# A six-sublayer decoder on one core: the second experts of group 1 in dense form, the order of work written anew

## The chip, the core and the metric

The kernel runs on one core of one Trainium2 chip. The time is device microseconds (us) of one execution; the kernel before has a median of 403.69 us over three runs (398.89 to 404.37). Five engines take part: PE (TensorE, matmuls and transposes; it loads weights ahead, listed as PEld), DVE (VectorE), ACT (ScalarE), POOL (GpSimd, which also issues the indirect transfers) and SP, which issues the other transfers.

## What is computed

The reference takes 8 sequences of 128 tokens with 128 features and applies six sublayers, each followed by a residual sum and a layer norm over the features: self-attention with 16 heads (layer 1), cross-attention with 8 heads (layer 2), a mixture of 16 routed and 2 shared experts (layer 3), a selective-scan block with 16 states (layer 4), a second cross-attention (layer 5), and a mixture of 8 experts of which each token uses two (layer 6). The last one is what the change is about:

```python
probs = softmax(x @ wg.T)                        # (tokens, 8)
topk_w, topk_idx = top_k(probs, 2)
topk_w = topk_w / topk_w.sum(-1)
expert_w = sum(one_hot(topk_idx) * topk_w)       # (tokens, 8), two of them not zero
h1, h3 = einsum('th,eih->tei', x, w1), einsum('th,eih->tei', x, w3)   # 128 -> 256 per expert
y = einsum('tei,ehi->teh', silu(h1) * h3, w2)    # 256 -> 128 per expert
out = einsum('te,teh->th', expert_w, y)
```

## The kernel before, in words

The tokens are in two groups, `g` 0 and 1, of four sequences (512 tokens) each. All weights lie on the core; everything between the layers stays there too. Each layer of each group is cut into steps, and one hand-written list, `PLAN` (L331 to L374), says in which order steps of both groups and of different layers follow each other. Every engine walks the same list and does its own share of each step in that order, waiting on semaphores for the others. So an engine that waits in one step holds up everything that stands behind that step in its own queue, though it may belong to the other group. SP and POOL follow the list too.

Names of steps in `PLAN` (`item`, L312): in attention layers `s0a s0b s1a s1b` (scores and their maxima), `m0 m1` (maxima turned), `e0a ... e1b` (turned scores and their exponentials), `w0 w1` (weighted values), `t0 t1` (turned back to tokens), then `project` (sum and statistics) and `norm`. In layer 4 `b0 ... b7` are the drives (PE spreads a row over the partitions, `spread`, L817, DVE multiplies, L1240), `n0 ... n7` the scans (DVE, L1249), `c0 ... c7` the read-outs (PE spread, DVE product L1259, and on POOL the sum of it, `add_read`, L1535 to L1545, two additions from `c1` on). `finish` closes the layer, and `project4` (L835) multiplies its result on PE.

Layer 3 is dense: `block3` (L711) does 128 hidden columns at once for all 512 tokens: two 128x512 fp32 products on PE, silu on ACT, two DVE products (the second with the gates that a bf16 product spreads over the partitions), and one 128x512 fp32 product down to the output (`down`, L694). `gates3` and `gate_rows` make the table of gates and turn it.

Layer 6 is sorted, for both groups. `route` (L681, DVE L1127) finds the two experts of each token; `gates` (L1142) their weights; `place` (PE L727, DVE L1150) counts where each of the 1024 (token, expert) rows goes when they are ordered by expert in 15 tiles of 128 rows; `scatter` (POOL, L1575) writes the rows to memory with 8 indirect transfers; SP loads them back (`load_rows`, L1664). Then per tile: `x` turns four tiles at once, `u` (`expand`) multiplies a tile by its owner's 128x512 weights, ACT takes silu, DVE multiplies (L1175); `h` turns the result (PE L767, DVE copy L1181); `d` (`lower`) multiplies it by the owner's down weights (L775), ACT scales by the gate (L1409), and POOL writes the tile's rows back in token order with an indirect transfer (L1587). `collect` (SP, L1670) loads them, and DVE adds both rows of a token to the residual (L1183), takes statistics and normalizes. A tile holds one of three PSUM pairs from `u` until `d` is copied out.

Where a normalization needs a square root's reciprocal, POOL computes it (L1530).

Of the kernel before, what the change touches and what calls it, by code (L numbers as in the profile page):

```python
# [30 lines left out]
NG = 2  # L31
# [39 lines left out]
def decoder(nc, packed, rows, ik_row, ik_tok, taps_row, blank, x, ctx_t, v_ctx, sorted_x, sorted_y, out):  # L71
# [6 lines left out]
    with ExitStack() as stack:  # L78
# [107 lines left out]
        tile_silu = [silu[0][:, 0:F_I], silu[0][:, F_I:2 * F_I], silu[1][:, 0:F_I]]  # L186
        tile_hidden = [hidden[0][:, 0:F_I], hidden[0][:, F_I:2 * F_I], hidden[1][:, 0:F_I]]
        tile_hidden_t = [hidden[1][:, F_I:2 * F_I], hidden[2][:, 0:F_I], hidden[2][:, F_I:2 * F_I]]
# [88 lines left out]
        MOE = {3: (A_E, A_BLOCKS)}  # L277
# [63 lines left out]
        PLAN += item("e0a m1", 2, 0) + item("norm second_norm", 1, 1) + item("keys", 2, 1)
        PLAN += item("e0b e1a w0", 2, 0) + item("prepare", 2, 1) + item("t0 e1b", 2, 0) + item("s0a s0b", 2, 1)
        PLAN += item("w1", 2, 0) + item("s1a", 2, 1) + item("t1", 2, 0) + item("s1b m0", 2, 1)
        PLAN += item("taps", 4, 0) + item("project", 2, 0) + item("m1", 2, 1) + item("norm", 2, 0)
        PLAN += item("tables", 3, 0) + item("e0a e0b", 2, 1) + item("route", 3, 0) + item("w0", 2, 1)
# [76 lines left out]
        def route6_rank(g):  # L422
            return [s[2] for s in only("route", (6,))].index(g) + 1
# [49 lines left out]
        def _(pe):  # L473
# [237 lines left out]
            def block3(g, k):  # L711
# [7 lines left out]
                if k:  # L719
# [1053 lines left out]
```

## Time and profile before

| what | value |
|---|---|
| median of 3 runs | 403.69 us (398.89, 403.69, 404.37) |
| profiled execution | 403.3 us, of which the traced span is 401.3 us |
| PE busy | 313.1 us (78%), of it 50.9 us dummy products (`keep_busy`, L500) |
| DVE busy | 277.7 us (69%) |
| ACT busy | 162.8 us (41%) |
| POOL busy | 137.4 us (34%) |
| mean granted TensorE clock | 0.89 of 2.4 GHz |

The time outside the span is 2.0 us. The engines are busy in turn, so the totals bound nothing by themselves; the table of stretches below says which engine is full where.

### The profile page before, as it was taken

How to read it: one execution, taken by the hardware profiler on the slowest of the kernel's cores; microseconds unless marked ns; L12 is line 12 of the kernel's file. 1: busy time of each engine (PE TensorE's matmuls, PEld its weight loads, DVE VectorE, ACT ScalarE, POOL GpSimd, SP SyncE). 2: the span in 40 equal slices, each digit the busy share in tenths (PEclk: the TensorE clock that was granted, in tenths of full speed). 3: DMA queues.
4: the chain of work that ended last, by engine and by line, in shares of the span. 5: the costliest groups of instructions: out<-in, count | busy, mean ns of one | idle time of the engine just before them, and what ended most of it. 6: DMA issues, size and time to landing. Idle time of an engine off the chain costs nothing. (4 is left out here: it accounts for less than half of the span.)

```text
span 401.3 us, 5531 instructions
## 1 busy us (share of the span) xinstructions
PE 313.1 (78%) x1964; PEld 171.7 (43%) x1964; DVE 277.7 (69%) x616; ACT 162.8 (41%) x260; POOL 137.4 (34%) x120
## 2 busy tenths in 40 slices
PE   3579998889689785888787867958578898889940
PEld 2234555565464353333232433523355465455520
DVE  0959888877743558787999999998766166333364
ACT  2316554343244237646425631650312645343420
POOL 5220002325100030036874032885026055753551
PEclk9859999998979988899879879998686998999985
DMA  7930000420202000000000000000001300322113
GB/s 266 422 167 2 2 2 0 154 101 3 25 2 28 0 0 1 0 2 0 0 1 0 2 1 0 2 0 0 2 7 49 101 26 33 109 87 84 34 34 104
DMA packets 19178, 18.57 MB, mean 46 GB/s; under 512 B 9680, under 2 KB 16848, under 8 KB 18992
## 3 DMA queue, kind: packets, MB, share of 16 engines
q1 hardware_dynamic: 17680, 15.19, 11.8%
q0 software_dynamic: 1472, 3.03, 2.3%
q8 instruction: 16, 0.26, 0.3%
q14 instruction: 10, 0.08, 0.1%
HBM read 14.66 MB, written 5.55 MB: 50 GB/s over the span
## 5 line engine op out<-in xcount | busy, mean ns | idle before, releaser
L500 PE MATMUL psum<-ones_b 128*128 128x512 bf16 x168 | 50.9, 423 | 20.6 <-DVE k_heads L1240 7.7
L1530 POOL TENSOR_TENSOR rstd<-var_eps,half 128x4 f32<-128x4 f32 x14 | 16.1, 1150 | 135.8 <-DVE var_eps L1021 135.7
L981 DVE TENSOR_REDUCE neg_max<-psum 128x8 f32<-128x1024 f32 x32 | 38.6, 1220 | 8.5 <-PE psum L557 8.0
L1587 POOL DMA_INDIRECT sorted_y<-k_heads x30 | 29.1, 971 | 38.6 <-ACT k_heads L1409 33.9
L1175 DVE TENSOR_TENSOR hidden<-silu,psum 128x256 f32<-128x256 f32 x30 | 12.4, 420 | 37.7 <-ACT silu L1404 37.7
L1249 DVE TENSOR_TENSOR_SCAN k_heads<-decay,k_heads 128x1024 f32<-128x1024 f32 x16 | 37.4, 2338 | 0.9 <-DVE k_heads L1240 0.2
L500 PEld LDWEIGHTS psum<-ones_b 128*128 128x128 bf16 x168 | 15.6, 104 | 47.9 <-issue 10.9
L1540 POOL TENSOR_TENSOR h_tok<-q_heads 128x512 f32<-128x512 f32 x12 | 25.2, 2097 | 30.9 <-DVE q_heads L1259 30.5
L1543 POOL TENSOR_TENSOR x_res<-x_res,h_tok 128x512 f32<-128x512 f32 x12 | 24.7, 2055 | 0.9
L1469 ACT ACTIVATE decay<-att_t,neg_a 128x508 f32<-128x508 f32 x32 | 20.9, 711 | 8.4 <-DVE k_heads L1249 7.3
L1028 DVE TENSOR_SCALAR x_tok<-h_tok,mean_var,rstd 128x128 f32<-128x128 f32 x48 | 19.2, 462 | 7.4 <-POOL rstd L1530 7.4
L715 PE MATMUL psum<-x_t,pack_moe 128*128 128x512 f32 x40 | 21.6, 673 | 1.5 <-DVE k_heads L1240 1.5
L1371 ACT ACTIVATE probs<-psum 128x1024 f32<-128x1024 f32 x16 | 16.2, 1022 | 16.4 <-PE psum L584 12.7
L1259 DVE TENSOR_TENSOR q_heads<-psum,k_heads 128x1024 f32<-128x1024 f32 x16 | 19.5, 1220 | 4.5 <-PE psum L823 4.3
L823 PE MATMUL psum<-bc_parts,sel_b 96*128 96x512 bf16 x64 | 21.4, 419 | 0.0
L1404 ACT ACTIVATE silu<-psum 128x256 f32<-128x256 f32 x30 | 11.3, 385 | 24.3 <-PE psum L760 24.3
L1240 DVE TENSOR_TENSOR k_heads<-psum,x_pe 128x1024 f32<-128x1024 f32 x16 | 19.5, 1220 | 1.1 <-PE psum L823 0.7
L775 PEld LDWEIGHTS psum<-pack_moe,hidden 128*128 128x128 f32 x120 | 16.0, 191 | 7.2 <-issue 7.1
L1329 ACT COPY x_t<-psum 128x512 f32<-128x512 f32 x10 | 5.9, 585 | 32.7 <-PE psum L507 32.7
L1375 ACT ACTIVATE probs<-psum,ik_keys 128x512 f32<-128x512 f32 x16 | 9.9, 686 | 21.8 <-PE psum L584 21.8
L1582 POOL DMA_INDIRECT sorted_x<-q_heads,spots x16 | 15.6, 975 | 8.4 <-issue 4.8
L760 PE MATMUL psum<-pack_moe,x_pe 128*128 x32 | 16.5, 628 | 2.2 <-ACT k_heads L1409 1.1
(230 smaller groups left out, 681.4 us busy)
## 6 DMA issues: line engine op xcount, KB each, us to landing
pack_moe<-in_pack_moe SPq DMA_DIRECT2D x1, 3076.0 KB, 17.6
sorted_x<-in_blank SPq DMA_DIRECT2D x2, 975.0 KB, 8.0
k_heads<-sorted_x SPq DMA_DIRECT2D x4, 260.0 KB, 3.2
ctx_sb<-in_ctx_t SPq DMA_DIRECT2D x2, 512.0 KB, 9.2
q_heads<-sorted_y SPq DMA_DIRECT2D x4, 256.0 KB, 3.0
pack_moe<-in_pack_moe SPq DMA_DIRECT2D x1, 968.0 KB, 10.2
k_heads<-sorted_x SPq DMA_DIRECT2D x2, 455.0 KB, 5.2
rows_sb<-in_rows SPq DMA_DIRECT2D x1, 896.0 KB, 7.3
```

The source lines that it names most:

```text
L500: mm(dst[:, 0:T], ones_b[:, 0:128], ones_b[:, 0:T], start=True, stop=True)
L715: last = mm(dst[:, i, :], W[name][:, k * 128:(k + 1) * 128], x_t[g][:, :], start=True, stop=True)
L823: last = mm(dst[:, i, :], sel32_b[0:96, row:row + 1].broadcast_to([96, 128]), bc_parts[g][:, :], start=True, stop=True)
L981: v.tensor_reduce(by_quad[:, 2 * half:2 * half + 2, 0:4], pair_at(label).rearrange("p s (j k) -> p s j k", j=4), AX, ALU.max, negate=True) ...
L1028: last = v.tensor_scalar(dst[g][:, b, :], h_tok[g][:, b, :], mean_var[g][:, b, 0:1], rstd[g][:, b:b + 1], ALU.subtract, ALU.mult)
L1240: v.tensor_tensor(drive[g], slot[4], delta_u[g].unsqueeze(1).broadcast_to([128, NS, T]), ALU.mult).then_inc(b_used, 1)
L1249: v.tensor_tensor_scan(state[g].rearrange("p n l -> p (n l)"), decay[c % 2][:, :, :].rearrange("p n l -> p (n l)"), drive[g].rearrange("p ...
L1259: v.tensor_tensor(read[g][c % 2], slot[5], state[g], ALU.mult).then_inc(c_used, 1)
L1469: last = sc.activation(later[i], later[2], ACT.Exp, scale=neg_a[:, c * NS + i:c * NS + i + 1])
L1540: last = p.tensor_tensor(pair, read[g][c % 2][:, 0, :], read[g][c % 2][:, 1, :], ALU.add)
L1543: last = p.tensor_tensor(y_sum[g], y_sum[g], y_pair[g], ALU.add)
L1587: p.indirect_dma_start(sorted_y[g], bass.IndirectOffsetOnAxis(ap=rows_to[g][j], axis=0), rows_x[g][:, j, 0:D], None).then_inc(rows_stored[ ...
```

## The change

Group 0 keeps layer 6 as it was. Group 1 gets it in dense form: no `place`, `scatter`, tiles and `collect`, but `route` and `gates` of layer 3's form, `gate_rows`, and 16 blocks of 128 hidden columns (8 experts of 256), each one as `block6` below does it. The gate multiplies the input of the `w3` side: once per expert DVE forms `x_gated`, and there is no product with the gates behind silu. The tile buffers of group 0 move to tensors of its own that layers 2 to 5 have done with, so a wait of ACT's on layer 3 goes. SP fills one table of rows less. `PLAN` is new from the first line to the last.

```diff
-        tile_silu = [silu[0][:, 0:F_I], silu[0][:, F_I:2 * F_I], silu[1][:, 0:F_I]]
+        tile_silu = [k_ctx_heads[0][:, 0, 0:F_I], k_ctx_heads[0][:, 0, F_I:2 * F_I], k_ctx_heads[0][:, 1, 0:F_I]]
...
+        x_gated = flat(att[1][:, :, :]), att_t[1][:, :]
...
-        MOE = {3: (A_E, A_BLOCKS)}
+        MOE = {3: (A_E, A_BLOCKS), 6: (F_E, F_E * F_I // 128)}
+        SORTED = [("route", 6, 0), ("gates", 6, 0), ("project", 6, 0)]
...
+            def block6(g, k):
+                n, blocks, per = block_nth(6, g, k), MOE[6][1], F_I // 128
+                e, s = k // per, 4 + k % 2
+
+                def gate(e):
+                    s = e % 2
+                    mm(claim(s, ("gate", 6, g, e), x_gated_ready, e + 1), sel32_b[0:96, e:e + 1].broadcast_to([96, 128]),
+                       gate_parts[g][:, :], start=True, stop=True).then_inc(full[s], 1)
+
+                dst = claim(s, ("up", 6, g, k), hidden_ready, n + 1)
+                mm(dst[:, 0, :], up_weights(e, 0, k % per), x_t[g][:, :], start=True, stop=True)
+                if k == 0:
+                    pe.wait_ge(gate_parts_ready, gate_rank(6, g))
+                    gate(0)
+                if k % per == 0:
+                    if e + 1 < F_E:
+                        gate(e + 1)
+                    pe.wait_ge(x_gated_ready, e + 1)
+                mm(dst[:, 1, :], up_weights(e, 1, k % per), x_gated[e % 2],
+                   start=True, stop=True).then_inc(full[s], 1)
+                if k:
+                    down(6, g, k - 1, W["w2"])
+                if k == blocks - 1:
+                    down(6, g, k, W["w2"])
...
+            def block6(g, k):
...
+                if k == 0:
+                    gate_x(0)
+                if k % per == 0 and k // per + 1 < F_E:
+                    gate_x(k // per + 1)
+                dve.wait_ge(silu_ready, n + 1)
+                dve.wait_ge(full[4 + k % 2], nth["up", 6, g, k])
+                if n >= 3:
+                    dve.wait_ge(hidden_used, n - 2)
+                v.tensor_tensor(hidden[n % 3][:, :], silu[n % 2][:, :], slot[4 + k % 2][:, 1, :], ALU.mult
+                                ).then_inc(hidden_ready, 1)
...
             def expand(g, j):
-                if tile_rank("expand", g, j) == 1:
-                    act.wait_ge(hidden_used, NG * A_BLOCKS)
...
-            for g in groups:
-                sp.dma_start(sorted_x[g], blank).then_inc(prefilled, 16)
+            sp.dma_start(sorted_x[0], blank).then_inc(prefilled, 16)
```

Of the list, the places that the prediction speaks of. First the beginning and the passage from layer 2 to layer 4, old (-) and new (+):

```diff
-        PLAN = item("prepare s0a s0b s1a m0 s1b s2a e0a", 1, 0) + item("prepare", 1, 1) + item("e0b", 1, 0)
...
-        PLAN += item("gates", 3, 0) + item("e1a e1b t0 w1", 2, 1) + item("gate_rows 0", 3, 0)
-        PLAN += item("delta_weights", 4, 0) + item("1 2 3 4", 3, 0) + item("t1", 2, 1)
-        PLAN += item("finish project norm", 3, 0) + item("project", 2, 1) + item("mamba_in", 4, 0)
-        PLAN += item("norm", 2, 1) + item("route", 3, 1) + item("keys", 5, 0) + item("gates", 3, 1)
-        PLAN += item("mamba_dt", 4, 0) + item("gate_rows", 3, 1) + item("mamba_ln", 4, 0) + item("0", 3, 1)
-        PLAN += item("keys", 5, 1) + item("1", 3, 1) + item("b0 n0 b1 c0 n1", 4, 0) + item("2 3", 3, 1)
+        PLAN = item("prepare s0a s0b", 1, 0) + item("keys", 2, 0) + item("m0 s1a s1b e0a s2a m1 e0b", 1, 0)
...
+        PLAN += item("gate_rows", 3, 0) + item("t1", 2, 1) + item("0 1 2", 3, 0) + item("project", 2, 1)
+        PLAN += item("3 4 finish", 3, 0) + item("norm", 2, 1) + item("project", 3, 0) + item("route", 3, 1)
+        PLAN += item("norm", 3, 0) + item("gates", 3, 1) + item("mamba_in", 4, 0) + item("gate_rows 0", 3, 1)
+        PLAN += item("mamba_dt mamba_ln", 4, 0) + item("1", 3, 1) + item("b0 mamba_z n0 b1 c0 n1", 4, 0)
```

Then from the end of group 0's layer 5 on:

```diff
-        PLAN += item("w1 t1", 5, 0) + item("c5 b6 n6 b7", 4, 1) + item("project", 5, 0)
-        PLAN += item("mamba_z c6", 4, 1) + item("norm", 5, 0) + item("n7 c7 finish", 4, 1)
-        PLAN += item("route", 6, 0) + item("project", 4, 1) + item("gates", 6, 0) + item("norm", 4, 1)
-        PLAN += item("place", 6, 0) + item("prepare s0a s0b s1a m0 s1b e0a e0b m1 w0 e1a", 5, 1)
-        PLAN += item("scatter", 6, 0) + item("t0 e1b", 5, 1) + item("x0", 6, 0) + item("w1", 5, 1)
-        PLAN += item("u0 u1 u2 x1 h0 h1 h2", 6, 0) + item("t1", 5, 1) + item("d0", 6, 0)
-        PLAN += item("project", 5, 1) + item("d1 d2 u3 u4 u5 h3", 6, 0) + item("norm", 5, 1)
...
+        PLAN += item("b3", 4, 1) + item("t0", 5, 0) + item("c2 n3", 4, 1) + item("w1 t1 project", 5, 0)
+        PLAN += item("c3", 4, 1) + item("norm", 5, 0) + item("b4", 4, 1)
+        PLAN += item("route gates place scatter", 6, 0) + item("n4 c4 b5 n5 c5 b6 mamba_z n6 b7 c6", 4, 1)
+        PLAN += item("x0", 6, 0) + item("n7 c7", 4, 1) + item("u0 u1 u2 x1 h0 d0", 6, 0) + item("finish", 4, 1)
+        PLAN += item("h1 h2", 6, 0) + item("project", 4, 1) + item("d1 d2 u3", 6, 0) + item("norm", 4, 1)
+        PLAN += item("u4", 6, 0) + item("prepare", 5, 1) + item("h3 h4 d3 d4", 6, 0) + item("s0a s0b", 5, 1)
+        PLAN += item("u5 u6 u7 x2 h5 h6 h7", 6, 0) + item("m0", 5, 1) + item("d5 d6 d7", 6, 0)
+        PLAN += item("s1a e0a s1b e0b m1 w0 e1a e1b", 5, 1) + item("u8 u9 u10", 6, 0) + item("t0 w1", 5, 1)
+        PLAN += item("h8 h9", 6, 0) + item("t1", 5, 1) + item("h10 d8 d9", 6, 0) + item("project", 5, 1)
+        PLAN += item("x3 u11 u12 d10 h11 h12 d11", 6, 0) + item("norm", 5, 1) + item("d12", 6, 0)
+        PLAN += item("route gates", 6, 1) + item("u13 u14", 6, 0) + item("gate_rows", 6, 1)
+        PLAN += item("h13 h14 d13 d14", 6, 0) + item("0 1 2 3", 6, 1) + item("collect", 6, 0)
+        PLAN += item("4 5 6 7 8 9 10 11 12 13", 6, 1) + item("project", 6, 0) + item("14 15 finish", 6, 1)
+        PLAN += item("norm", 6, 0) + item("project norm", 6, 1)
```

## Rows read from the trace of the kernel before

**Rows 1.** The page's first part: busy time of each engine, share of the span.

```profile
PE 313.1 (78%) x1964; PEld 171.7 (43%) x1964; DVE 277.7 (69%) x616; ACT 162.8 (41%) x260; POOL 137.4 (34%) x120
```

**Rows 2.** Stretches: from:to, length, busy of each engine, PEclk, DMA share, GB/s.

```profile
30.00:109.90 79.90, 71.21 (x752) 43.77 (x751) 65.47 (x162) 36.66 (x51) 13.66 (x13) 0.97 0.13 36
109.90:167.10 57.20, 46.93 (x225) 25.16 (x223) 31.67 (x112) 25.54 (x38) 4.83 (x6) 0.86 0.05 5
167.10:235.80 68.70, 52.21 (x184) 22.09 (x184) 62.63 (x75) 32.97 (x42) 33.27 (x16) 0.92 0.00 1
235.80:296.60 60.80, 45.46 (x294) 23.43 (x293) 53.74 (x89) 20.54 (x32) 27.00 (x14) 0.86 0.00 1
296.60:328.60 32.00, 28.73 (x218) 18.12 (x218) 17.23 (x51) 14.27 (x27) 11.79 (x12) 0.84 0.19 53
328.60:386.40 57.80, 50.69 (x242) 30.75 (x240) 23.68 (x82) 25.53 (x61) 31.96 (x34) 0.97 0.21 65
```

**Rows 3.** Chain that ended last: start, length, what, in order of time.

```profile
308.12 3.99 DMA sorted_x<-q_heads,spots
312.12 2.83 DMA k_heads<-sorted_x
...
386.04 0.38 ACT k_heads L1409
```

**Rows 4.** Timeline of DVE: start, length, line; in brackets idle before.

```profile
28.26 0.75 DVE L934 TENSOR_SCALAR k_t<-psum,pack_first 128x512 f32<-128x512 f32 x1 [3.96 <-PE psum L635]
...
115.17 0.22 DVE L1112 TENSOR_REDUCE gate_sum<-gate_exp 128x4 f32<-128x64 f32 x1
...
117.10 0.23 DVE L1125 TENSOR_TENSOR gates<-logits,gates 128x64 bf16<-128x64 f32 x1
...
151.60 0.23 DVE L1080 COPY logits<-psum 128x64 f32<-128x64 f32 x1 [3.16 <-PE psum L690]
...
167.11 1.22 DVE L1240 TENSOR_TENSOR k_heads<-psum,x_pe 128x1024 f32<-128x1024 f32 x1
...
277.35 1.22 DVE L1259 TENSOR_TENSOR q_heads<-psum,k_heads 128x1024 f32<-128x1024 f32 x1 [1.73 <-PE psum L823]
...
292.06 0.69 DVE L1044 TENSOR_TENSOR h_tok<-psum,x_tok 128x512 f32<-128x512 f32 x1 [3.03 <-PE psum L514]
...
327.52 1.11 DVE L1028 TENSOR_SCALAR x_tok<-h_tok,mean_var,rstd 128x128 f32<-128x128 f32 x4
...
331.53 0.19 DVE L1080 COPY logits<-psum 128x32 f32<-128x32 f32 x1 [2.24 <-PE psum L690]
...
335.23 0.22 DVE L1166 TENSOR_REDUCE spots<-spot_picked 128x8 uint32<-128x64 f32 x1
...
394.67 0.87 DVE L1016 BATCH_NORM_STATS2 stats<-h_tok 128x6 f32<-128x128 f32 x4
```

**Rows 5.** Timeline of PE: one block of layer 3 and the next one's start.

```profile
125.18 1.88 PE L715 MATMUL psum<-x_t,pack_moe 128*128 128x512 f32 x4
...
127.12 1.02 PE L701 MATMUL psum<-hidden,pack_moe 128*128 128x512 f32 x2
127.98 1.88 PE L715 MATMUL psum<-x_t,pack_moe 128*128 128x512 f32 x4
```

**Rows 6.** Groups by line in 328.6:386.4: busy, mean ns, idle before.

```profile
L1175 DVE TENSOR_TENSOR hidden<-silu,psum 128x256 f32<-128x256 f32 x24 | 10.1, 421 | 30.6 <-ACT silu L1404 30.6
```

**Rows 7.** Timeline of POOL: read-out sums, then the first and last of eight scatters.

```profile
258.81 3.27 POOL L1540 TENSOR_TENSOR h_tok<-q_heads 128x512 f32<-128x512 f32 x1
262.16 1.27 POOL L1543 TENSOR_TENSOR x_res<-x_res,h_tok 128x512 f32<-128x512 f32 x1
...
299.02 1.22 POOL L1582 DMA_INDIRECT sorted_x<-q_heads,spots  x1 [3.58 <-DVE spots L1166]
...
308.12 0.96 POOL L1582 DMA_INDIRECT sorted_x<-q_heads,spots  x1 [0.30 <-issue]
```

**Rows 8.** Groups by line, whole span, DVE in the scan layer.

```profile
L1249 DVE TENSOR_TENSOR_SCAN k_heads<-decay,k_heads 128x1024 f32<-128x1024 f32 x16 | 37.4, 2338 | 0.9 <-DVE k_heads L1240 0.2
```

More of the change, by code:

```diff
@@ L341, in decoder @@
[L341 to L345, printed above, removed]
@@ new lines, in decoder @@
+        PLAN += item("s1b m0", 2, 0) + item("project", 1, 1) + item("e0a e0b m1", 2, 0) + item("taps", 4, 0)
+        PLAN += item("e1a w0 e1b", 2, 0) + item("norm", 1, 1) + item("t0 w1", 2, 0) + item("second_norm", 1, 1)
+        PLAN += item("prepare", 2, 1) + item("t1", 2, 0) + item("s0a s0b", 2, 1) + item("project", 2, 0)
+        PLAN += item("m0 s1a", 2, 1) + item("norm", 2, 0) + item("s1b e0a", 2, 1) + item("route", 3, 0)
+        PLAN += item("e0b m1", 2, 1) + item("gates", 3, 0) + item("w0 e1a e1b t0 w1", 2, 1)
@@ L422, in route6_rank, with spread_gates_rank, up_weights @@
         def route6_rank(g):
-            return [s[2] for s in only("route", (6,))].index(g) + 1
+            return 1
+        def spread_gates_rank(layer, g):
+            return [step for step in only("gates") if step[:3] not in SORTED].index(("gates", layer, g, 0)) + 1
+        def up_weights(e, side, c):
+            at_ = 2 * F_I * e + F_I * side + 128 * c
+            return W["w13"][:, at_:at_ + 128]
         def place_rank(g):
@@ L887, in _ @@
                     read_out(g, n)
-                elif step == "project" and layer in MOE:
+                elif step == "project" and layer in MOE and (step, layer, g) not in SORTED:
                     moe_to_tok(layer, g)
@@ L1085, in logits_top, with route @@
                 then(last)
-            def route3(g):
-                layer, experts = 3, EXPERTS[3]
+            def route(layer, g):
+                experts = EXPERTS[layer]
                 lg = logits[:, :, 0:experts]
@@ L1207, in block3, with gate_x @@
                                     ).then_inc(hidden_ready, 1)
+            def block6(g, k):
+                n, per = block_nth(6, g, k), F_I // 128
+                def gate_x(e):
+                    s = e % 2
+                    dve.wait_ge(full[s], nth["gate", 6, g, e])
+                    v.tensor_tensor(x_gated[e % 2], x_t[g][:, :], slot[s], ALU.mult
+                                    ).then_inc(x_gated_ready, 1)
+                if k == 0:
[8 more added lines that the diff above has]
+                                ).then_inc(hidden_ready, 1)
             def mamba_in(g):
@@ L1286, in _ @@
                 elif step == "route":
[L1287 removed]
+                    if (step, layer, g) in SORTED:
+                        route6(g)
+                    else:
+                        route(layer, g)
                 elif step == "gates":
[L1289 removed]
+                    if (step, layer, g) in SORTED:
+                        gates6(g)
+                    else:
+                        gates_of(layer, g)
                 elif step == "block":
[L1291 removed]
+                    (block3 if layer == 3 else block6)(g, n)
                 elif step == "place":
@@ L1297, in _ @@
                     turn_h(g, n)
-                elif step == "project" and layer == 6:
+                elif (step, layer, g) in SORTED:
                     collect(g)
@@ L1487, in _ @@
                     copy_x_t(layer, g)
-                    if layer == 6:
+                    if (step, layer, g) in SORTED:
                         number_rows(g)
```

70 lines of the change are left out of this document (31 added, 39 removed).

## The prediction

> **What bounds the kernel now.** The order of reading was: the busy totals, a cut of the span into stretches, the chain that ended last, and then the timelines of single engines where two steps meet. The totals [rows 1] show PE at 78% and DVE at 69%, so no engine bounds the whole. The stretches [rows 2] show who is full where. From 30 to 110 us (layers 1 and 2) PE is busy 71.2 of 79.9 us. From 110 to 167 (layer 3 and the way into the scans) nobody is full: PE 46.9 and DVE 31.7 of 57.2. In both scan stretches DVE is the limit, 62.6 of 68.7 and 53.7 of 60.8, while PE has room though much of it is dummy work. From 296.6 on, where group 1's layer 5 and then the tiles of layer 6 run, PE is busy 28.7 of 32.0 and 50.7 of 57.8. The chain [rows 3] adds the passages where no engine works: the last scatter of group 0 takes 3.99 us to land, the load of the sorted rows 2.83 us, and at the end, after the last tile's copy on ACT at 386.4, the statistics of group 1 start only at 394.67 [rows 4]. So the tail is a PE stretch of 24 tiles, then 14.9 us of store, load, sum and norm.
>
> **The end: from group 1's norm of layer 5 to the last instruction.** Before, this norm ends at 328.63 [rows 4], and the rest takes 401.3 - 328.6 = 72.7 us. After, only two or three tiles of group 0 are left there, and group 1's dense experts follow.
> The way in: 2.9 us from the norm to the copy of the logits (331.53, the same steps as now); then route and gates, of which the gates alone took 117.33 - 115.17 = 2.2 us in layer 3 [rows 4]. I put route at about as much, and turning the gates, copying them, spreading them and the first x_gated (one DVE product of a 128x512 PSUM tile, 0.69) at 2.0: together 9.1 us (7.5 to 11). PE has the last tiles and the gate-free side of block 0 to do in it.
> The blocks: layer 3's block has the same three fp32 products and one bf16 product, and the same silu and DVE work behind it; one starts 127.98 - 125.18 = 2.80 us after the other with PE never idle [rows 5]. A block in layer 6 spreads a gate only every second time; with about 0.86 for an fp32 product and 0.21 for a spread (3 x 0.86 + 0.21 = 2.80), the 47 products and 6 spreads that are left come to 41.7 us, and behind the last one silu and product stand bare for about 0.6: 42.3. DVE has 24 products of 0.69 beside it (16.6 us), so it is not the limit. The rows that this replaces, per tile: 57.8 us held 24 tiles and some 3.6 us of route and place, 2.26 us a tile [rows 2]; 15 tiles are 34 us, so dense costs PE more, not less.
> The way out: copy, turn, add about 2.0, then statistics to the end as now, 401.3 - 394.67 = 6.6. No scatter, no lower, no collect stands in it; group 0's own collect has more than 30 us of blocks over it. POOL loses 23 indirect transfers, which nothing but the chain's passages above waited for.
> Sum: 9.1 + 42.3 + 2.0 + 6.6 = 60.0 against 72.7: **-12.7** (-16 to -8).
>
> **Group 1's layer 5.** Before it takes 32.0 us at a granted clock of 0.84, with six expands inside [rows 2]. After, expands u5 to u12 and the rest of tiles 3 to 11 lie inside: about 4.5 tiles more, at 2.26 us 10 us of PE. Against this, PE idled 3.3 us and lost about 28.7 x 0.16 = 4.6 us to the lower clock, and a fuller PE gets both back in part. +10 - 8 = **+2** (-2 to +6).
>
> **The scan stretch of group 1.** Here work is moved to where DVE is full, so nearly all of it counts. Route, gates and place of group 0 stood in the wait for project4 or behind the norm; now only one drive (1.22) stands between the norm of layer 5 and them. Bare on DVE: the 2.9 us chain less that drive, 1.7; and the short operations themselves, which group 1 did in 335.45 - 331.53 = 3.9 us from the copy of the logits to the spots [rows 4].
> Then POOL: its queue has the eight scatters ahead of the sums of c4, c5 and c6. Eight issues took 309.08 - 299.02 = 10.1 us, and a sum 3.27 + 1.27 = 4.5 [rows 7]. DVE may not do c6 before the sum of c4 is done, and not finish before that of c6. From the spots on, POOL has c4 summed at 10.1 + 4.5 = 14.6, c5 at 19.1, c6 at 23.6. DVE alone, with scans of 2.34 [rows 8] and drives and read-outs of 1.22, would reach finish at 18.4. So finish comes 5.2 us late. Within this delay fit the first three tiles' DVE work (operations of 0.42 on 128x256 [rows 6]), the sorted rows' way (10.1 - 1.0 + 3.99 + 2.83 = 16.0, x0 then c7's spread behind it on PE), and silu's table.
> Back come: the wait for project4, whose dummy products can now run ahead of the result (3.03 us idle before 292.06, of which I count 2.9), the 1.73 us of idle at 277.35 behind mamba_z's products, and about 1.0 of norm that POOL stretched [rows 4].
> Sum: 1.7 + 3.9 + 5.2 - 2.9 - 1.7 - 1.0 = **+5.2** (0 to +12).
> What the trace cannot show is a scatter beside scans: both came after the last of them. Its nearest rows are the sums of the read-outs, 1.27 us free and 3.27 with a scan over them [rows 7]. So the scatter takes between 10.1 and, with three scans of about 2 us in the way, 16 us; I take 10.1, the rows of the scatter itself.
> The Trainium skill speaks against this place (SBUF — State Buffer, Who interferes with whom): a VectorE instruction with two SBUF inputs holds up a GpSimd instruction that reads SBUF until it is through. The stretched sums agree with it (3.27 against 1.27, one scan); whether an indirect transfer's issue counts as such a read, no run here shows. By the rule, read that way, the stretch would cost what the third rival below says.
>
> **Layers 1 to 4 up to there.** The list is new here too, and no work is added. Two passages can be priced. (a) Layer 2 of group 1 is closed within layer 3 of group 0, and route of group 1 runs before group 0's norm; the 3.16 us for which DVE waited at 151.60 then fall into a filled stretch, and PE no longer waits for the gates. But the same steps now stand before the norm of layer 3, which starts the scan layer about 5 us later. Walking both, the first drive, now at 167.11 [rows 4], comes about 1.4 us earlier. (b) keys of layer 2 move into the beginning, where DVE stands 3.96 us at 28.26: about 2 us of DVE and 3.5 of PE come out of the full stretch, but the first maxima's turn waits for them. I give it -1.6. Together **-3**, between -8 (the 8.7 us that PE idles from 30 to 110 is about all there is) and +3.
>
> **The small edits.** The shared tile buffers and the ACT wait on layer 3 cost nothing (that layer is long done), and the fill that goes stands on SP's queue with nothing late behind it.
>
> **Sum:** -12.7 + 2 + 5.2 - 3 = -8.5 us. The profiled execution took 403.3 (span 401.3), which gives 394.8 us; it stands 0.4 below the median of the runs shown, so the same sum holds against either.
>
> **Rivals.**
> 1. *The new list is better in layers 1 to 4 than my walk.* For it: PE idles 10.3 us and DVE 25.5 from 110 to 167 [rows 2]. Against: the chains there are long, and I find no step taken out of them. At -8 instead of -3: 389.8.
> 2. *The gain is eaten.* The list's beginning gives nothing and group 1's layer 5, full of tiles, takes its upper price: -12.7 + 6 + 5.2 + 0 = -1.5, 401.8. For it: dense costs PE more columns than tiles; against: PE's idle and its low clock in that stretch.
> 3. *POOL becomes the bound of the scans (slower).* Place: POOL's queue between the sums of c3 and c4. Price: three scans each hold an issue for 2 us, so the scatter takes 16, and two of the three sums behind it are held at both additions (6.4 instead of 4.5): finish comes 6 + 3.8 = 9.8 us later still, 404.6. It decides from 8.5 us of such delay on. For it: the stretched sums [rows 7]; against: an issue near 0.96 at both ends of the eight, though never beside a scan.
> 4. *The dense form does not run at the pace of layer 3,* since each expert's x_gated is late: 8 times about 1 us, 402.8. Against: the spread for the next expert is issued a whole expert ahead.
>
> **How the numbers follow.** Chances: forecast 0.47, first rival 0.18, second 0.17, third 0.11, fourth 0.07. Low end 386, between the first rival and the sum of the lower ends; high end 405, which takes in rivals 2 and 4 and the third; about 2 in 10 lie outside. A change of under 2% (8 us) can hardly be told from none in this kernel. The forecast lies almost on that line, so a little over half of it and all but a rest of rival 1 are faster by over 2%: 0.46. Slower by over 2% needs rival 3 with the upper ends of others: 0.10. Within 2%: 0.44.
>
> **What would show it.** In the changed profile: blocks of layer 6 at 2.6 to 2.8 us with PE full; norm of layer 5, group 1, about 4 us later than 328.6; from it to the end about 60 us; scatters of 0.96 within the scans and c6 and finish waiting for POOL; the first drive near 164 to 166. The forecast is wrong if scatters are over 1.5 us each, if a block takes over 3 us, or if the first drive comes before 162 or after 170.

## The result and the profile after

The changed kernel took **406.7 us** (median of 4, 406.3 to 407.5) against 404.0 for the kernel before in the same comparison: ratio 1.0123, interval 1.0069 to 1.0177. That is about 1% slower, clear of noise though under 2%, where 394.8 was forecast with 386 to 405 as the range. Ratios here and below compare fast runs alone, those within 1.5% of a kernel's fastest, so they can differ from the ratio of two medians. The profiled execution has a span of 405.2 us against 401.3.

The busy totals of the changed kernel, the page's first part, answer to [rows 1]:

```profile
PE 332.1 (82%) x1933; PEld 173.7 (43%) x1933; DVE 281.1 (69%) x602; ACT 162.5 (40%) x245; POOL 113.5 (28%) x97
```

PE has 19 us more to do and POOL 24 us less. Where the time went is read from five marks on DVE's timeline. The numbers in this table are starts; those of before that [rows 4] do not hold are from the same view of its trace.

| mark | before | after | moved by | the stretch up to it |
|---|---|---|---|---|
| first drive, group 0 | 167.11 | 166.85 | -0.3 | -0.3 |
| first scan of group 1 | 230.27 | 232.69 | +2.4 | +2.7 |
| group 1's norm of layer 4 | 295.47 | 309.57 | +14.1 | +11.7 |
| group 1's norm of layer 5 | 327.52 | 341.01 | +13.5 | -0.6 |
| last norm | 397.29 | 401.85 | +4.6 | -8.9 |
| end of the span | 401.3 | 405.2 | +3.9 | -0.7 |

Each column is one execution. The same beginning of the list stands in nine other runs of this study, and there the first scan of group 1 starts between 230.7 and 233.9; a move of 2 us at one mark is not told from chance by this table alone.

The stretches of the changed kernel, cut at the last four marks (from:to, length, busy time of PE, PEld, DVE, ACT and POOL, PEclk, DMA share, GB/s):

```profile
232.70:309.60 76.90, 58.92 (x327) 29.85 (x328) 61.19 (x104) 27.22 (x45) 36.28 (x24) 0.78 0.08 21
309.60:341.00 31.40, 29.83 (x251) 18.84 (x249) 18.66 (x49) 17.21 (x34) 10.42 (x11) 1.00 0.06 20
341.00:401.85 60.85, 53.31 (x151) 24.75 (x150) 28.20 (x84) 16.23 (x28) 6.50 (x7) 0.96 0.06 19
```

And the same cut of the kernel before, which differs from that of [rows 2]:

```profile
230.30:295.50 65.20, 47.23 (x301) 24.06 (x299) 58.11 (x91) 20.54 (x32) 31.16 (x16) 0.87 0.00 1
295.50:327.50 32.00, 28.36 (x214) 17.79 (x214) 17.23 (x50) 13.71 (x26) 11.00 (x11) 0.84 0.18 51
327.50:397.30 69.80, 52.02 (x248) 31.53 (x247) 31.37 (x115) 26.48 (x63) 36.80 (x39) 0.92 0.22 69
```

The end became 9 us shorter, layer 5 of group 1 cost nothing though it holds more tiles (PE 29.8 of 31.4 us, clock 1.00 instead of 0.84), and the scan stretch of group 1 took 11.7 us more. In it, POOL's timeline answers to [rows 7] (start, length, line; in brackets the idle time before):

```profile
275.39 2.80 POOL L1642 DMA_INDIRECT sorted_x<-q_heads,spots  x1 [8.54 <-DVE spots L1202]
278.49 0.96 POOL L1642 DMA_INDIRECT sorted_x<-q_heads,spots  x1 [0.30 <-issue]
279.75 2.94 POOL L1642 DMA_INDIRECT sorted_x<-q_heads,spots  x1 [0.30 <-issue]
283.00 0.96 POOL L1642 DMA_INDIRECT sorted_x<-q_heads,spots  x1 [0.31 <-issue]
284.26 0.95 POOL L1642 DMA_INDIRECT sorted_x<-q_heads,spots  x1 [0.30 <-issue]
285.52 1.94 POOL L1642 DMA_INDIRECT sorted_x<-q_heads,spots  x1 [0.30 <-issue]
...
289.03 0.95 POOL L1642 DMA_INDIRECT sorted_x<-q_heads,spots  x1 [0.30 <-issue]
290.00 1.28 POOL L1600 TENSOR_TENSOR h_tok<-q_heads 128x512 f32<-128x512 f32 x1
...
294.05 3.27 POOL L1603 TENSOR_TENSOR x_res<-x_res,h_tok 128x512 f32<-128x512 f32 x1
...
298.75 1.27 POOL L1603 TENSOR_TENSOR x_res<-x_res,h_tok 128x512 f32<-128x512 f32 x1
```

DVE's timeline beside it:

```profile
274.88 2.28 DVE L1305 TENSOR_TENSOR_SCAN k_heads<-decay,k_heads 128x1024 f32<-128x1024 f32 x1
...
279.64 2.29 DVE L1305 TENSOR_TENSOR_SCAN k_heads<-decay,k_heads 128x1024 f32<-128x1024 f32 x1
...
284.41 2.29 DVE L1305 TENSOR_TENSOR_SCAN k_heads<-decay,k_heads 128x1024 f32<-128x1024 f32 x1
288.44 1.22 DVE L1296 TENSOR_TENSOR k_heads<-psum,x_pe 128x1024 f32<-128x1024 f32 x1 [1.74 <-PE psum L856]
292.71 1.23 DVE L1315 TENSOR_TENSOR q_heads<-psum,k_heads 128x1024 f32<-128x1024 f32 x1 [3.05 <-POOL x_res L1603]
...
297.41 1.23 DVE L1315 TENSOR_TENSOR q_heads<-psum,k_heads 128x1024 f32<-128x1024 f32 x1 [1.15 <-POOL x_res L1603]
...
301.50 0.74 DVE L1321 SCALAR_TENSOR_TENSOR q_t<-k_t,pack_mamba,x_res 128x512 f32<-128x512 f32 x1
...
306.19 0.69 DVE L1077 TENSOR_TENSOR h_tok<-psum,x_tok 128x512 f32<-128x512 f32 x1 [1.95 <-PE psum L522]
```

The reader is to see two things. First, every scatter issue that begins inside a scan lasts until 0.8 to 1.0 us after that scan's end (275.39 + 2.80 = 278.19, the scan ends at 277.16), and the others take 0.95 or 0.96. Eight issues last 14.6 us instead of 10.1. Second, the sums of c4, c5 and c6 stand behind them, from 290.00 to 300.02, and DVE waits for these at c6 (3.05) and c7 (1.15). At c7 PE is close behind POOL: its spread for c7 is done at 297.23, the sum of c5 at 297.32, and in six other runs with x0 in its place PE is the later one (DVE then waits 1.34 to 1.64 us for it).

### The profile page after: what moved, and what is told of

The parts are those of the page before. It is cut to its first block and busy times, and to the rows that moved or that the text cites. A ratio compares the mean times of both kernels' runs of the same rounds, so it can differ in the third digit from the quotient of the medians.

```text
span 405.2 us, 5334 instructions
## 1 busy us (share of the span) xinstructions
PE 332.1 (82%) x1933; PEld 173.7 (43%) x1933; DVE 281.1 (69%) x602; ACT 162.5 (40%) x245; POOL 113.5 (28%) x97
## 5 line engine op out<-in xcount | busy, mean ns | idle before, releaser
L1014 DVE TENSOR_REDUCE neg_max<-psum 128x8 f32<-128x1024 f32 x32 | 38.3, 1218 | 10.1 <-PE psum L565 9.8
L508 PEld LDWEIGHTS psum<-ones_b 128*128 128x128 bf16 x168 | 15.9, 105 | 45.0 <-issue 12.4
L1481 ACT ACTIVATE silu<-psum 128x512 f32<-128x512 f32 x26 | 15.5, 597 | 47.6 <-PE psum L753 33.2
L1600 POOL TENSOR_TENSOR h_tok<-q_heads 128x512 f32<-128x512 f32 x12 | 21.2, 1768 | 31.2 <-DVE q_heads L1315 30.8
L709 PE MATMUL psum<-hidden,pack_moe 128*128 128x512 f32 x52 | 27.0, 601 | 1.6 <-DVE hidden L1242 1.3
L1262 DVE TENSOR_TENSOR hidden<-silu,psum 128x512 f32<-128x512 f32 x16 | 11.0, 688 | 19.1 <-ACT silu L1481 19.1
L1647 POOL DMA_INDIRECT sorted_y<-k_heads x15 | 14.8, 987 | 33.3 <-ACT k_heads L1469 30.7
L856 PE MATMUL psum<-bc_parts,sel_b 96*128 96x512 bf16 x64 | 24.1, 466 | 0.0
L1603 POOL TENSOR_TENSOR x_res<-x_res,h_tok 128x512 f32<-128x512 f32 x12 | 19.4, 1616 | 0.9
L723 PE MATMUL psum<-x_t,pack_moe 128*128 128x512 f32 x40 | 18.8, 597 | 0.0
L515 PE MATMUL psum<-pack_first,x_tok 128*128 128x128 f32 x40 | 9.4, 331 | 9.8 <-DVE x_tok L1061 9.7
L745 PE MATMUL psum<-x_t,pack_moe 128*128 128x512 f32 x32 | 16.9, 610 | 0.0
L826 PE MATMUL psum<-padded,v_space 128*128 128x512 f32 x32 | 15.5, 629 | 1.4 <-issue 0.7
```

Of the source, the lines that this page charges most:

```text
L508: mm(dst[:, 0:T], ones_b[:, 0:128], ones_b[:, 0:T], start=True, stop=True)
L709: mm(slot[3], w[:, k * 128:(k + 1) * 128], hidden[n % 3][:, :], start=k == 0, stop=k == blocks - 1).then_inc(hidden_used, 1)
L745: mm(dst[:, 0, :], up_weights(e, 0, k % per), x_t[g][:, :], start=True, stop=True)
L856: last = mm(dst[:, i, :], sel32_b[0:96, row:row + 1].broadcast_to([96, 128]), bc_parts[g][:, :], start=True, stop=True)
L1014: v.tensor_reduce(by_quad[:, 2 * half:2 * half + 2, 0:4], pair_at(label).rearrange("p s (j k) -> p s j k", j=4), AX, ALU.max, negate=True) ...
L1600: last = p.tensor_tensor(pair, read[g][c % 2][:, 0, :], read[g][c % 2][:, 1, :], ALU.add)
```

## Experiments

Ratios are to the kernel before, run beside each; the changed kernel stands at 1.0123.

**1. The scatter off POOL.** The edit:

```diff
-                        p.indirect_dma_start(sorted_x[g], row_at(g, i, b), numbered[g][:, b, i, :], None
-                                             ).then_inc(scattered[g], 16)
...
+                for b in range(G):
+                    sp.dma_start(sorted_x[g][b * 256:(b + 1) * 256, :].rearrange("(i p) d -> p i d", p=128),
+                                 numbered[g][:, b, :, :]).then_inc(scattered[g], 16)
```

> The changed kernel with the eight scatters of group 0 taken off POOL: the numbered rows are stored by four plain stores on SP's queue instead, so the rows reach the tiles unsorted (left out: the sorting; the amount of work stays). Theory A (the scatter in POOL's queue holds the sums of c4 to c6 and, through its landing, x0): the last norm of layer 4 starts 7 to 10 us earlier than the 309.6 us of the changed kernel, and the whole takes 396 to 400 us instead of 406.7. Rival B (layers 1 to 4 of the new list lost the gain): 404 or more, the norm within 2 us of where it was. Rival C (the dense blocks and PE's columns eat the gain): the norm comes earlier, but at least half of that is lost again behind it, 403 or more.

Measured: 0.9949 (0.9890 to 1.0008), 7 us less than the changed kernel by the ratios, 5.8 by the spans (399.4 against 405.2). Its stretches, cut at the same marks:

```profile
232.30:303.90 71.60, 58.30 (x327) 29.31 (x327) 60.95 (x104) 27.11 (x45) 27.76 (x16) 0.79 0.08 23
303.90:335.30 31.40, 29.79 (x251) 18.78 (x249) 18.66 (x49) 17.20 (x34) 10.37 (x11) 1.00 0.06 20
335.30:396.10 60.80, 53.27 (x152) 24.75 (x150) 28.24 (x85) 16.23 (x28) 6.54 (x7) 0.96 0.06 19
```

Only the scan stretch changed, by 5.3 us (6.3 from the scan behind the spots, n4, to the norm; the steps ahead of it, whose code is the same, took 1.1 more in this execution); what it gives is kept to the last instruction. Theory A holds, with a size below its 7 to 10: the stretch is still 6.4 us longer than before, without any scatter on POOL. The rivals are out as the cause of these 5 to 7 us.

**2. The first tiles out of the scans.** The scatter stays; the rest goes behind the norm.

```diff
-        PLAN += item("x0", 6, 0) + item("n7 c7", 4, 1) + item("u0 u1 u2 x1 h0 d0", 6, 0) + item("finish", 4, 1)
-        PLAN += item("h1 h2", 6, 0) + item("project", 4, 1) + item("d1 d2 u3", 6, 0) + item("norm", 4, 1)
+        PLAN += item("n7 c7 finish project norm", 4, 1)
+        PLAN += item("x0 u0 u1 u2 x1 h0 h1 h2 d0 d1 d2 u3", 6, 0)
```

> The changed kernel with the scatter where it is, but x0 and the first four tiles behind group 1's norm of layer 4 instead of between its last scans and that norm. If the sums queued behind the scatter hold the scans (theory A1), the norm starts 0 to 3 us earlier than 309.6, and the whole takes 409 to 414, since some 7 us of tile work lose their cover. If it is x0 and the tiles, on PE and DVE, that hold c7 and finish (theory A2), the norm starts 6 to 9 us earlier, and the whole takes 403 to 407.

Measured: 1.0242 (1.0186 to 1.0297), 412.8 us, within the range of A1. The norm starts at 310.15, 0.6 us later where A1 has 0 to 3 earlier, and A2 6 to 9. So it is A1. DVE's timeline of this kernel shows the waits for the sums bare, at c6, c7 and finish:

```profile
293.43 1.23 DVE L1315 TENSOR_TENSOR q_heads<-psum,k_heads 128x1024 f32<-128x1024 f32 x1 [4.75 <-POOL x_res L1603]
...
298.13 1.23 DVE L1315 TENSOR_TENSOR q_heads<-psum,k_heads 128x1024 f32<-128x1024 f32 x1 [1.15 <-POOL x_res L1603]
300.75 0.75 DVE L1321 SCALAR_TENSOR_TENSOR q_t<-k_t,pack_mamba,x_res 128x512 f32<-128x512 f32 x1 [1.40 <-POOL x_res L1603]
```

**3. The old front.** The old list up to group 0's norm of layer 4, in two cuts; the seams are:

```diff
 old_front, behind the old list's item("project", 4, 0):
+        PLAN += item("n0 c0", 4, 1) + item("norm", 4, 0)
 old_front2, at the same place:
+        PLAN += item("norm", 4, 0) + item("n0 c0", 4, 1)
```

> The changed kernel with the old list up to the norm of group 0 behind layer 4, and the new list from there on. If the new front is worth nothing (theory A: the first drive came 0.3 us earlier with it), 405 to 409 us. If the new front lost time (rival B), 398 to 403. If it gained the 3 us that the forecast gave it, 409 to 411.

> The changed kernel with the old list up to the sum of group 0 behind layer 4, and the new list from group 0's norm of layer 4 on (the first transplant met the new list one scan later, and DVE stood still at the seam). Ratios go to the kernel before; the changed kernel stood at 1.012 and the straight stores at 0.995. If the old front is 2 us ahead at that norm, as the sum's statistics of the first transplant were (228.1 against 230.3 us), the ratio is 1.005 to 1.009. If the fronts are equal, 1.010 to 1.015. If the new front gains the 3 us of the forecast, 1.018 to 1.021.

Measured: 1.0212 (1.0158 to 1.0266) and 1.0122 (1.0039 to 1.0205). The first met the new list one scan too late: DVE idled 3.60 us behind the norm (in the second cut it does not), so it tells of the seam and not of the front. The second equals the changed kernel: in the whole the new front is worth nothing, with some 3 us either way not excluded. By the marks the old front is ahead at the first scan of group 1 (230.50 against 232.69) and level at the second (244.86 against 244.85), with DVE waiting 0.97 and 1.82 us for PE between them. So an earlier first scan is not yet time won.

**4. Two orders at the end.**

```diff
-        PLAN += item("h13 h14 d13 d14", 6, 0) + item("0 1 2 3", 6, 1) + item("collect", 6, 0)
-        PLAN += item("4 5 6 7 8 9 10 11 12 13", 6, 1) + item("project", 6, 0) + item("14 15 finish", 6, 1)
-        PLAN += item("norm", 6, 0) + item("project norm", 6, 1)
+        PLAN += item("h13 h14", 6, 0) + item("spread", 6, 1) + item("d13 d14", 6, 0) + item("0 1 2 3", 6, 1)
+        PLAN += item("collect", 6, 0) + item("4 5 6", 6, 1) + item("project", 6, 0) + item("7 8 9", 6, 1)
+        PLAN += item("norm", 6, 0) + item("10 11 12 13 14 15 finish", 6, 1)
+        PLAN += item("project norm", 6, 1)
```

(`spread` is the first two gate spreads on PE and the first two x_gated on DVE.)

> The changed kernel with two edits behind group 1's norm of layer 5: the first two gate spreads and their products stand ahead of d13 and d14 instead of behind block 0's first product, and group 0's sum, statistics and norm stand behind blocks 6 and 9 instead of 13 and 15. If PE's order at the way in costs 1.5 to 3 us and DVE's order at the way out 1.2 us, 402.5 to 404 us. If PE makes the same columns later anyway (rival C), 406 or more.

Measured: 1.0077 (1.0025 to 1.0128), 1.9 us below the changed kernel; from the norm of layer 5 to the last norm 58.6 us instead of 60.8. The median, 405.8, lies between the two cases. All 2.2 us came at the way in: the first gated product starts 10.0 us behind the norm's end instead of 12.3, and the order at the way out gave nothing (44.1 us from that product to the last sum in both). In the changed kernel PE's timeline shows the first gate spread 3.6 us behind the copy's end at 349.64, with d13, d14 and block 0's first product ahead of it:

```profile
351.84 1.53 PE L745 MATMUL psum<-x_t,pack_moe 128*128 128x512 f32 x2
353.21 0.60 PE L741 MATMUL psum<-gate_parts,sel_b 96*128 96x512 bf16 x2
354.37 1.12 PE L753 MATMUL psum<-att,pack_moe 128*128 128x512 f32 x2 [0.57 <-DVE att L1251]
```

In this one the spread runs at once, and the first gated product follows the first up product without a gap:

```profile
350.31 0.60 PE L738 MATMUL psum<-gate_parts,sel_b 96*128 96x512 bf16 x2
...
351.82 1.12 PE L751 MATMUL psum<-x_t,pack_moe 128*128 128x512 f32 x2
352.78 1.02 PE L756 MATMUL psum<-att,pack_moe 128*128 128x512 f32 x2
```

**5. The sums on PE.** Group 1's read-outs c4 to c7 are added up by PE with the unit matrix in PSUM; the list has y4 to y7 for it, and x0 and the tiles stand behind finish.

```diff
+                for i in range(2):
+                    last = mm(slot[3], ident, read[g][c % 2][:, i, :], start=c == 4 and i == 0, stop=c == 7 and i == 1)
+                last.then_inc(full[3] if c == 7 else y_sum_ready, 1)
```

> The changed kernel, scatter in its place, but the sums of group 1's last four read-outs are made by PE (products with the unit matrix, added up in PSUM) in place of dummy products, and x0 and the first tiles stand behind finish. Theory A (POOL's queue, scatter then sums, is what the last scans wait for): the waits of 3.05 and 1.15 us ahead of c6 and c7 go, the last scan starts 4 us earlier than 293.97, the norm behind layer 4 at 303 to 305 instead of 309.6, ratio 0.996 to 1.003. Rival (PE at its low clock, or the scatter's hold on DVE itself, sets the pace): the last scan within 1.5 us of where it was, ratio 1.008 or more.

Measured: 1.0116 (1.0025 to 1.0207). The waits for POOL are gone and the last scan starts 2.4 us earlier, between the two expectations, with DVE waiting for PE instead (1.25 us ahead of b7, 1.81 ahead of c7). The ratio is in the rival's range: the norm comes later all the same. DVE's timeline:

```profile
291.56 2.29 DVE L1317 TENSOR_TENSOR_SCAN k_heads<-decay,k_heads 128x1024 f32<-128x1024 f32 x1
295.65 1.23 DVE L1327 TENSOR_TENSOR q_heads<-psum,k_heads 128x1024 f32<-128x1024 f32 x1 [1.81 <-PE psum L857]
...
304.52 0.17 DVE L1066 TENSOR_SCALAR var_eps<-mean_var 128x4 f32<-128x4 f32 x1
...
310.75 0.42 DVE L1223 TENSOR_TENSOR ctx_sb<-k_ctx_heads,psum 128x256 f32<-128x256 f32 x1 [2.66 <-ACT k_ctx_heads L1481]
311.09 1.11 DVE L1073 TENSOR_SCALAR x_tok<-h_tok,mean_var,rstd 128x128 f32<-128x128 f32 x4
```

The sum ahead of the norm comes 3.7 us earlier (302.47 against 306.19) and the variance is there at 304.7, but the norm starts at 311.09: my new order put the steps of u0 to u3 ahead of it on DVE. What POOL's queue had cost was not saved in this order.

**6. Dense on the old list.** The old list, with only group 1's layer 6 dense.

```diff
-        PLAN += item("d5", 6, 0) + item("place", 6, 1) + item("u6", 6, 0) + item("scatter", 6, 1)
+        PLAN += item("d5", 6, 0) + item("gate_rows", 6, 1) + item("u6", 6, 0)
...
+        PLAN += item("h13 h14 d13 d14", 6, 0) + item("0 1 2 3 4 5 6", 6, 1) + item("collect", 6, 0)
+        PLAN += item("7 8 9 10 11 12 13", 6, 1) + item("project", 6, 0) + item("14 15 finish", 6, 1)
```

> The kernel before with one edit: group 1's experts dense, and only what layer 6 of group 1 needs written anew in the list; scatter, tiles and all before stay where they were. If the dense form itself gains at the end what the forecast sums up (its way out 14.9 us shorter, blocks costing what tiles cost), 392 to 397 us. If the gain needs the tiles moved forward, because 15 tiles of group 0 and 16 blocks are too much PE behind the scatter's old place, 400 to 408.

Measured: 1.0197 (1.0095 to 1.0298), median 410.9, the second case and above its 400 to 408. Up to the norm of layer 5 it is the kernel before; from there to the last norm it takes 77.8 us instead of 69.8:

```profile
326.80:404.60 77.80, 67.30 (x217) 33.11 (x216) 34.27 (x100) 22.65 (x45) 14.72 (x16) 0.96 0.07 23
```

PE is busy 67.3 us in it against 52.0. The dense form alone costs 8 us, and the shorter way out is in that already. The new list makes this stretch 17 us shorter (60.85) by putting nearly all tiles of group 0 ahead of it, and pays for that in the scans.

**7. No dummy products where PE is full.** They are left out of group 1's turns of x behind the norms of layers 4 and 5, and of its two kinds of turns in layer 5; the trace has 20 fewer of them.

```diff
-                keep_busy(dst, {2: 0, 3: 0, 4: 6, 5: 8, 6: 4}[layer])
+                keep_busy(dst, {2: 0, 3: 0, 4: 6, 5: 8 * (1 - g), 6: 4 * (1 - g)}[layer])
-                keep_busy(dst, 2 if layer == 5 else 0)
+                keep_busy(dst, 2 if layer == 5 and g == 0 else 0)
```

> The changed kernel without the dummy products of group 1 from the norm of layer 4 on (21 of 512 columns ahead of x_t of layers 5 and 6 and of layer 5's turns, 4.9 us of PE by the trace). If PE is full there and they cost what they take, 2 to 4 us less, ratio 1.002 to 1.007. If they only fill waits, ratio 1.010 to 1.014; if the clock falls without them, more.

> The kernel before without the same dummy products. If they cost only where PE is full (28.7 of 32.0 us busy there before, at a clock of 0.84, against 29.5 of 31.1 at 1.00 in the changed kernel), ratio 0.998 to 1.004. If they cost what they take anywhere, 0.990 to 0.995.

Measured on the changed kernel: 1.0025 (0.9989 to 1.0062), and by the marks 2.7 us less behind the norm of layer 4 (layer 5 30.65 us instead of 31.4, from there to the last norm 59.0 instead of 60.8), the first case. The whole does not show it as clearly: the medians are 406.4 and 406.7, and the profiled execution has the same span as the changed kernel's (405.2), since the stretches ahead, whose code is the same, ended 2.7 us later in it. On the kernel before there is no verdict: five of six executions took 406.8 to 410.8 us at a mean granted clock of 0.864 to 0.876, and one 399.4 at 0.897, where 23 executions of the kernel before have 0.886 to 0.901. That fits none of the expectations. In the profiled one of the five, group 1's layer 5 takes 34.7 us at a clock of 0.70 instead of 32.0 at 0.84; that the missing dummies do this is not shown, as the sixth execution stands against it.

**8. Finish ahead of the tiles.** One step moved.

```diff
-item("u0 u1 u2 x1 h0 d0", 6, 0) + item("finish", 4, 1)
+item("finish", 4, 1) + item("u0 u1 u2 x1 h0 d0", 6, 0)
```

> The changed kernel with one step moved: group 1's finish stands ahead of u0, u1 and u2 of group 0 instead of behind them and d0. If DVE's order holds finish back (it ran at 301.5 us, 2.9 us after the last read-out, with three tile products and a copy in between), h_tok's sum comes 1.5 to 3 us earlier and the ratio falls from 1.012 to 1.005 to 1.009. If the last sum on POOL and then PE's order ahead of project4 (u0 to u2, h0, d0) set it, nothing moves: 1.010 or more.

Measured: 1.0116 (1.0089 to 1.0144): nothing, so the place of finish among the tiles on DVE is not what costs. Finish now starts at once behind POOL's last sum, but the sum ahead of the norm follows POOL's by 8.0 us instead of 6.2, with DVE waiting 2.74 us for PE: what stands ahead of project4 on PE sets it.

**9. Several edits together.** The edits of 4, 5 and 7 and of the old front, and in best1, best2, best3 and best4 also

```diff
-item("c3", 4, 1) + item("norm", 5, 0) + item("b4", 4, 1)
+item("c3 mamba_z", 4, 1) + item("norm", 5, 0) + item("b4", 4, 1)
```

and, in best2, best3 and best4, group 1's norm of layer 4 right behind u0, u1, u2, h0 and d0. In best2 and best3 the tiles within group 1's layer 5 are put in a new order as well, in threes. The expectations say which kernel has which edits.

> The changed kernel with the old front as in the second transplant, the sums on PE, the z products of group 1 ahead of group 0's norm of layer 5 instead of among the last scans, and the two edits of the end. If the parts add up (2 from the front, 5 to 6 from the sums, 1.7 from the z products, 2 from the end), ratio 0.982 to 0.990. If they hide behind each other, 0.995 or more.

> The changed kernel with five edits together: sums of the last read-outs on PE, z products ahead of group 0's norm of layer 5, group 1's norm of layer 4 and its x_t ahead of all but the first tile's steps (in the first combined kernel the norm waited from 300.9 to 306.1 us behind tile work on DVE), the two edits of the end, no dummy products in group 1's layers 5 and 6. If the wait behind the tiles was bare, norm of layer 4 at 300 to 303 us, ratio 0.975 to 0.988. If PE's columns behind x0 are the bound, so that tiles put off come back later, 0.993 to 1.003.

> As the kernel with the five edits, with the old front up to group 0's sum behind layer 4. The fronts measured equal (1.0122 against 1.0123), so within 0.4% of it.

> The changed kernel with the two edits of the end and without the dummy products of group 1 from the norm of layer 4 on. If both cost PE time (1.9 and 2.7 us by the traces of the single runs), they add up: ratio 0.998 to 1.003. If they take from the same idle time: 1.004 to 1.008.

> As the kernel without dummies and with the edits of the end, and besides the sums of the last read-outs on PE, the z products earlier, and group 1's norm of layer 4 ahead of all but the first tile's steps; layer 5's order left as it is. If POOL's queue is the rest of the loss, ratio 0.985 to 0.993. If PE's columns behind x0 take it back, 0.998 to 1.004.

Measured, in this order: 1.0098 (1.0055 to 1.0142), 1.0203 (1.0147 to 1.0258), 1.0291 (1.0227 to 1.0355), 1.0007 (0.9960 to 1.0055) and 1.0051 (1.0011 to 1.0091). In best1 the parts hide behind each other. best2 is outside both its cases, best3 is 0.9% above it where 0.4% was the most expected, and best4 is just above its second case. In best2 the norm of layer 4 came at 304.06, 1 us past what was expected, but layer 5 behind it took 42.3 us instead of 31.4, with PE busy 34.5 of it instead of 29.8. Tile steps had moved behind the norm, and PE idled 7.7 us where it had idled 1.6; that the tiles in threes wait on each other is the likely reason and was not tested alone. In best4, with the old order there, the scan stretch is 69.8 us, layer 5 35.1 and the end 57.9. In best5 the end's order and the dummies add up by its ratio, though its 12 executions scatter (400.3 to 407.8). No kernel of the study is faster than the one before beyond its interval. Of those that sort, best5 has the lowest ratio and best4 the lower median (403.3 against 404.8, the kernel before 403.2), so these two are not told apart, and both are within 1% of it.

## Why the prediction was wrong

The span was forecast 8.5 us shorter and came out 3.9 longer, 12.4 apart. The scan stretch makes up 6.5 of it, layers 1 to 4 5.4, the end 3.1, and group 1's layer 5 takes 2.6 off. The third rival's mechanism showed, in the place it named: scans held three of the eight issues, which is also one of the signs that the prediction gave for being wrong (over 1.5 us each). Its price did not: POOL was through its queue 25.5 us behind the spots (300.02 - 274.50), where the forecast has 23.6 and the rival, 9.8 later, 33.4. That the whole came out near the rival's 404.6 is chance, since most of the miss lies in other terms.

- **The scan stretch, +5.2, came out at +11.7.** Three steps are told apart. *"I take 10.1, the rows of the scatter itself"* was wrong: 14.6, next to the 16 of the other bound, and begun 0.9 behind the spots. The three sums behind it gave most of that back, 10.0 us instead of 13.5, since only one of their six additions met a scan (3.27 at 294.05). Finish could start at 300.02, when the last sum was done, and started at 301.50 behind three tile products and a copy (experiment 8: moving it ahead of them gained nothing); from the spots at 274.50 DVE's own pace of 18.4 us gives 292.9, so finish came 8.6 us late where 5.2 stood in the sum. The pace itself was right: without the scatter on POOL, c7 ended 18.3 us behind the spots' place. *The "come back" terms* (2.9 + 1.7 + 1.0) brought some 3.9, 2.2 and 1.7 of the first two and nothing of the third. From the start of finish to the sum ahead of the norm DVE took 6.9 us before and takes 4.7 now, 2.2 less; the products of project4 need the result of finish, and DVE still waits 1.95 us for them. The wait at the z products costs nothing any more: here DVE waits 1.74 us (eight products in 4.53 us, begun at a clock of 0.50), but c6 behind them waits for POOL all the same, 4.37 to 4.76 us in the runs where that wait is under 0.5. And POOL still stretches a norm, 3.24 us here and 3.14 before. *The added operations* were right: 1.98 of wait and 3.9 of route, gates and place against 1.7 and 3.9. These steps come to 8.6 - 3.9 + 5.9 = 10.6. Besides, group 0's norm of layer 4 (2.05 us) left the stretch for the one ahead of it, four waits for PE in layer 5's steps (2.0 us between 241 and 251) are new, and 1.1 us stays unexplained.

The norm and finish in the kernel before, which answer to 264.20 and 301.50 in the changed one:

```profile
278.49 3.14 DVE L1028 TENSOR_SCALAR x_tok<-h_tok,mean_var,rstd 128x128 f32<-128x128 f32 x4
...
285.20 0.75 DVE L1265 SCALAR_TENSOR_TENSOR q_t<-k_t,pack_mamba,x_res 128x512 f32<-128x512 f32 x1
```

- **Layers 1 to 4, -3, came out at +2.4** at the first scan of group 1, of which 1.1 is the norm that now stands ahead of it. The step at fault is "walking both": the router's logits of group 1 did come 6 us earlier (145.36 against 151.60), but the wait came back behind the gates, where DVE now stands 5.73 us, and the first drive came only 0.3 earlier:

```profile
156.52 0.69 DVE L1235 TENSOR_TENSOR hidden<-silu,psum 128x512 f32<-128x512 f32 x1 [5.73 <-ACT silu L1481]
```

  Even the 0.3 is not told from chance. In the ten profiled executions with the new front group 0's first scan starts at 166.8 to 169.9 (mean 168.3), in the seven with the old one at 164.8 to 168.4 (mean 166.4). The old front in the changed kernel measured the same in the whole, so the term is about zero and not -3.
- **The end, -12.7, came out at -9.6.** The way out (2.1 + 6.0 us) and the blocks (42.8 from the first gated product to the last, against 42.3) were right; PE's timeline answers to [rows 5]:

```profile
384.78 1.02 PE L745 MATMUL psum<-x_t,pack_moe 128*128 128x512 f32 x2
...
387.58 1.02 PE L745 MATMUL psum<-x_t,pack_moe 128*128 128x512 f32 x2
...
390.15 1.02 PE L745 MATMUL psum<-x_t,pack_moe 128*128 128x512 f32 x2
```

  A block with a spread takes 2.80 us and one without 2.57, as worked out. Mis-sized was *the way in*, 9.1: it took 12.3, because the first gate spread stood behind the last tiles' steps in PE's queue. I had counted the gates' own steps and not what was queued ahead of them on PE. Experiment 4, with the spreads moved ahead, won back 2.2 of the 3.2 us.
- **Group 1's layer 5, +2, came out at -0.6.** The 8 us that were to come back were nearly right: PE's clock came back in full (1.00 from 0.84, 4.5 us of its 28.4), and its idle time fell from 3.6 to 1.6. Mis-sized was the 10 for the tiles: busy time times clock grew by 6.0 us (from 28.4 x 0.84 to 29.8), an estimate from these rows.

Of the other rivals, the first did not show (layers 1 to 4 gave nothing), the second by half (that it has too, but layer 5 took no more time), and the fourth is out by the blocks. What stays open is which step of the old and the new front gives and takes what, since only their sum was measured, and how much PE's lower clock in the scan stretch (0.78 against 0.87) adds to it.

The Trainium skill's rule (SBUF — State Buffer, Who interferes with whom), that a VectorE instruction with two SBUF inputs holds up a GpSimd instruction that reads SBUF, agrees with the rows of the scatter: the scan has two such inputs, and an issue begun within it lasted 1.94 to 2.94 us instead of 0.96. Whether the issue's reads or something else of it are held, no run here shows.

## What to carry to other kernels

Before a long queue of GpSimd transfers is moved into a stretch, add up all that GpSimd has to do there: here 14.6 us of scatter and 10 of sums stood against 18.4 us of VectorE, and each part had been hidden in its old place. A wait that a matmul's own length makes does not go away by giving the engine more to do ahead of it; count the products behind the result as bare. And the dense form did not pay by itself here: alone it cost 8 us, and orders that run group 0's tiles earlier brought the kernel back to equal (best4, best5) and not below.

## What the hardware showed unexpectedly

- One scatter issue began at 284.26, 0.15 us ahead of a scan, and took 0.95 us with the scan running over it: begun first, it was not held. The same issue did the same in the run of experiment 2 (284.98 against 285.12, 0.96 us).
- Leaving the same dummy products out gave 2.7 us by the marks where PE was full at clock 1.00. In the kernel before, at 0.84 in that stretch, it gave nothing that could be measured: five of six executions were slower, at a lower clock (0.864 to 0.876), and one was not (0.897). Why is open.
- With the tiles taken out (experiment 2), PE stood idle 7.28 us ahead of c7's spread and 4.08 ahead of project4, and the products of project4 ran at a granted clock of 0.50, 0.63 to 0.80 us a pair. In the changed kernel, with the tiles ahead of them, they ran at 1.00, 0.39 a pair. So the tiles gave back part of what they cost.
